# Issuing the write of the maxima into the Q stack from SyncE's queue in place of ScalarE's

## The chip, the cores and the metric

The kernel runs on one core of a Trainium2 chip. The metric is the device time of one execution in microseconds (us), and lower is better.

## The reference

Two transformer layers run over eight sequences (B = 8) of T = 512 tokens with D = 256 channels and H = 16 heads of 16 channels. Layer 0 is a conditioned block with causal attention and an MLP, layer 1 has full attention and no MLP. Cut to what matters here:

```python
# layer 0 (per sequence)
mod = silu(condition) @ Wada + bada                      # shifts, scales, gates
xm = layernorm(x, g1, be1) * (1 + sc_a) + sh_a
scores = einsum('bhqd,bhkd->bhqk', q, k) * hd ** -0.5     # causal mask
x = x + gt_a * (softmax(scores) @ v @ Wproj + bproj)
xm = layernorm(x, g2, be2) * (1 + sc_m) + sh_m
x = x + gt_m * (gelu(xm @ W1 + b1) @ W2 + b2)
# layer 1
h = gamma * ln(x) + beta
energy = einsum('bhqd,bhkd->bhqk', q, k)
out = softmax(energy) / D ** 0.5 @ v
h1 = out @ Wp.T + bp + x
return sln(h1) + h1
```

A softmax needs the maximum of every row of scores before the exponential. The change concerns the way in which these maxima reach the matmul that computes the scores.

## The kernel before

**Scan and attend.** Every attention is done twice over. A *scan* (`s` in the order below; line 806, with the mask at 809) computes one tile of 128 query rows by 512 keys on TensorE (PE) into one of two PSUM banks `SX`, and VectorE (DVE) reduces it to one maximum per row (line 623, into `MX`). An *attend* step (`a` and `p`) computes scores transposed, keys by queries, into three PSUM banks `SC` (line 793, mask at 796); ScalarE (ACT) takes the exponential into `E` (line 500), and PE multiplies it by V into `OP` (line 781). In the transposed layout the maximum can't be a bias of the activation, so it is put into the matmul itself. The stack `QS[layer]` has 96 rows of Q (in six cuts of 16 rows) and three rows more, 96 to 98, that hold minus the row maximum in three bf16 pieces; `KS` has ones there. So the contraction is 99 rows deep and subtracts the maximum.

**The maxima's way.** Sixteen heads are done in halves `a` and `b`, for each of the two layers: the chunks are `max0a`, `max0b`, `max1a`, `max1b`, once per sequence each, 32 in all. In each, GpSimd (POOL) splits eight heads' maxima into three pieces (lines 438 to 444), PE transposes them (line 922), ACT copies the bank to the SBUF tile `NT`, 24 x 512 in bf16 (line 549), and a DMA of 24 KB writes `NT` to rows 96 to 98 of `QS` (line 551). The first attend step of a half, `s` = 0 or `s` = 8, waits on PE for that DMA (line 826, semaphore `max_dma`), and the next copy to `NT` waits for it too.

**Order.** The order is written out by hand. `RING` is a list of pieces that every engine walks through, each doing its own share, and one walk is a *pass*: pass `i` attends layer 0 of sequence `i` and layer 1 of sequence `i - 1`, and scans ahead. Around the four chunks the list reads:

```python
... last0 s pack0 max1a s s v0 s a p recip0 s s a s ...
... up_7 max1b s p s s down_0 hold1 s a ...
... last1 pack1 s q1 s k1 max0a            # end of a pass; the next begins:
recip1 s s v1 s s s s a s s stackq1 s s p s stackk1 s scale1 a s s keep0 ...
... norm_o p s s nm0b a p s s max0b s a s stat_a ...
```

**SyncE (SP)** has no arithmetic; it waits on semaphores and issues DMAs in the order of the list. `pack0` and `pack1` wait for the last output of an attention (`out_act`, set by line 487) and issue five DMAs that gather the sums (`RS`, line 334) and the outputs (`OC`, line 336, four times 128 KB). `recip0` and `recip1` issue the reciprocals' way out and back (lines 342 and 347) and a row load (356 or 360). `stackq` and `stackk` issue six DMAs each (line 383), `keep0` loads the next input (366) and `close1` stores the output (370). Passes 1 to 7 have both `pack0` and `max1a`; pass 0 has no `max1a` and pass 8 no `pack0`.

Of the kernel before, what the change touches and what calls it, by code (L numbers as in the profile page):

```python
# [27 lines left out]
H = 16  # L28
# [8 lines left out]
CUT_ROWS = CUTS * HD  # L37
ALL_ROWS = CUT_ROWS + 3
# [76 lines left out]
def wait(eng, sem, value):  # L115
    if value > 0:
        eng.wait_ge(sem, value)
# [53 lines left out]
def two_layers(nc, x, cond_t, wqkv0, wproj0, w1, w2, wada, wqkv1, wp1, wgb1, vecs, bv1, bp1, out):  # L171
    ctx = ExitStack()
    with ctx:
# [20 lines left out]
        QS = [sb("QS0", [P, H, T], BF16), sb("QS1", [P, H, T], BF16)]  # L194
# [22 lines left out]
        NT = sb("NT", [3 * H // 2, T], BF16)  # L217
# [50 lines left out]
        dense_done = sem("dense_done")  # L268
# [13 lines left out]
        max_dma = [sem("max_dma0"), sem("max_dma1")]  # L282
# [18 lines left out]
        @block.sync  # L301
        def _(sp):

            sp.dma_start(CT[:], cond_t).then_inc(cond_load, 16)
            by_row = wada.rearrange("(k p) n -> p k n", p=P)
            sp.dma_start(WADA[:, :, 0:2 * D], by_row[:, :, 0:2 * D]).then_inc(ada_load, 16)
            sp.dma_start(XIN[:], x[0].rearrange("(t p) d -> p t d", p=P)).then_inc(x_dma, 16)
            sp.dma_start(WQKV[0][:], wqkv0.rearrange("(k p) n -> p k n", p=P)).then_inc(qkv_load[0], 16)
            sp.dma_start(WADA[:, :, 2 * D:6 * D], by_row[:, :, 2 * D:6 * D]).then_inc(mod_load, 16)
            sp.dma_start(WGB, wgb1.rearrange("(k p) n -> p k n", p=P)).then_inc(mod_load, 16)  # L310
            sp.wait_ge(ones_pool, 1)
            for n in range(2):
                sp.dma_start(KS[n][CUT_ROWS:ALL_ROWS, :, :], ONES).then_inc(ones_load, 16)

            def work(at, kind, what, b):
                if kind != "chunk":
                    return
                if what == "v0" and b == 0:
                    sp.dma_start(WP[0][:], wproj0.rearrange("(k p) n -> p k n", p=P)).then_inc(proj_load[0], 16)
                    sp.dma_start(W1[:], w1.rearrange("(k p) n -> p k n", p=P)).then_inc(up_load, 16)  # L320
                    sp.dma_start(W2[:], w2.rearrange("(k p) n -> p k n", p=P)).then_inc(down_load, 16)
                    sp.dma_start(WQKV[1][:], wqkv1.rearrange("(k p) n -> p k n", p=P)).then_inc(qkv_load[1], 16)
                    sp.dma_start(WP[1][:], wp1.rearrange("(k p) n -> p k n", p=P)).then_inc(proj_load[1], 16)
                    sp.dma_start(BV1[:], bv1.unsqueeze(0).to_broadcast([P, D])).then_inc(bias_load, 16)
                    sp.dma_start(BP1[:], bp1.unsqueeze(0).to_broadcast([P, D])).then_inc(bias_load, 16)
                elif what == "rows":
                    sp.wait_ge(set_dve, ROWS_READY)
                    sp.dma_start(rows_dram, ROWS.rearrange("p (r d) -> p r d", d=D)).then_inc(rows_out, 16)
                elif what in ("pack0", "pack1"):

                    wait(sp, out_act, at["group"].at())
                    wait(sp, dense_full, at["dense"].at())
                    wait(sp, recip_dve, at["sums"].at())
                    sp.dma_start(RS[:], OE[HD:P:32, :, :]).then_inc(compact_dma, 16)
                    for j in range(4):
                        sp.dma_start(OC[64 * (j % 2):64 * (j % 2) + 64, j // 2, :],
                                     OE[32 * j:32 * j + HD, :, :]).then_inc(compact_dma, 16)
                elif what in ("recip0", "recip1"):

                    wait(sp, recip_dve, at["sums"].at(1, 1))  # L340
                    wait(sp, spread_dma, at["sums"].at(64))
                    sp.dma_start(sums_dram.rearrange("j g (c n) -> (j g c) n", c=8), RR[:])\
                        .then_inc(recip_dma, 16)
                    wait(sp, recip_dma, at["sums"].at(16, 16))
                    wait(sp, scaled_dve, at["sums"].at())
                    for j in range(4):
                        sp.dma_start(RB[64 * (j % 2):64 * (j % 2) + 64, j // 2, :],
                                     sums_dram[j].unsqueeze(0).to_broadcast([HD, GROUPS, T]))\
                            .then_inc(spread_dma, 16)
                    if what == "recip0":  # L350

                        wait(sp, bias_pool, at["bias"].at())
                        wait(sp, res_dve, at["res"].at())
                        if b == 0:
                            sp.wait_ge(rows_out, 16)
                        sp.dma_start(ROW0[:], rows_dram[bass.ds(b, 1), 0:4, :].to_broadcast([P, 4, D]))\
                            .then_inc(row0_dma, 16)
                    else:
                        wait(sp, close_pool, at["close"].at(3))
                        sp.dma_start(ROW1[:], rows_dram[bass.ds(b, 1), 4:6, :].to_broadcast([P, 2, D]))\  # L360
                            .then_inc(row1_dma, 16)
                elif what == "keep0":

                    wait(sp, keep_dve, at["keep"].at(1, 1))
                    if b + 1 < B:
                        sp.dma_start(XIN[:], x[bass.ds(b + 1, 1)].rearrange("a (t p) d -> p (a t) d", p=P))\
                            .then_inc(x_dma, 16)
                elif what == "close1":
                    wait(sp, close_pool, at["close"].at(3, 3))
                    sp.dma_start(out[bass.ds(b, 1)].rearrange("a (t p) d -> p (a t) d", p=P), OUT[:])\  # L370
                        .then_inc(store_dma, 16)
                elif what in ("stackq0", "stackq1", "stackk0", "stackk1"):
                    n, side = int(what[-1]), "qk".index(what[5])

                    wait(sp, high_act, at["high"].at())
                    if n == 0:
                        wait(sp, cut_pool, at["low"].at())
                    else:
                        wait(sp, cut_dve, at["low1"].at())
                    if side == 0:  # L380
                        wait(sp, pv_done, at["step"].at())
                    for r in range(CUTS):
                        sp.dma_start((QS, KS)[side][n][r:CUT_ROWS:CUTS, :, :],  # L383
                                     PART[:, side, (Q_PARTS, K_PARTS)[side][r], :, :])\
                            .then_inc(stack_dma[n], 16)

            run_passes(work)
            sp.wait_ge(store_dma, 16 * B)

# [83 lines left out]
        def _(act):  # L473
# [15 lines left out]
            def work(at, kind, what, b):  # L489
# [37 lines left out]
                elif what in ("q0", "k0", "q1", "k1"):  # L527
                    side = "qk".index(what[0])

                    wait(act, stack_dma[0], at["stack0"].at(192))  # L530
                    wait(act, stack_dma[1], at["stack1"].at(192))
                    for t in range(2):
                        part = PART[:, side, 0, t, :]
                        if what[1] == "0":
                            ins = a.activation(part, bank(t)[:], ACT.Copy)
                        else:
                            ins = a.activation(part, bank(t)[:], ACT.Identity,
                                               bias=BQK1[:, 2 * side + t:2 * side + t + 1])
                        ins.then_inc(high_act, 1)
                elif what.startswith("up_"):  # L540
                    ht = int(what[-1])
                    a.activation(HID[:, ht, :], bank(0)[:], ACT.Gelu, bias=B1[:, ht:ht + 1])\  # L542
                        .then_inc(dense_done, 1)
                elif what in ("max0a", "max0b", "max1a", "max1b"):
                    n, first = int(what[3]), H // 2 * "ab".index(what[4])
                    psum = bank(0)
                    wait(act, max_dma[0], at["max0"].at(16))
                    wait(act, max_dma[1], at["max1"].at(16))
                    a.activation(NT[:], psum.bitcast(BF16)[0:3 * H // 2, 0:T], ACT.Copy).then_inc(dense_done, 1)  # L549
                    wait(act, dense_done, c.at(1, 1))  # L550
                    act.dma_start(QS[n][CUT_ROWS:ALL_ROWS, first:first + H // 2, :], NT[:]).then_inc(max_dma[n], 16)

            run_passes(work)

# [427 lines left out]
```

## Time and profile before

| | |
|---|---|
| median of 3 runs | 1471.73 us |
| lowest and highest | 1468.3 and 1472.59 us |
| the profiled execution | 1463.25 us |
| its span | 1461.4 us |
| mean granted TensorE clock | 0.939 |
| PE, DVE, ACT, POOL busy | 87%, 59%, 46%, 16% |

The span is what the trace covers; the profiled execution's own time is 1.85 us longer. It was 8.5 us under the median of the other runs. In the profile, SPq and ACTq are DMA-issuing instructions on SyncE's and ScalarE's queues. They don't count as busy time, so an issue on ScalarE shows as idle time of ACT.

### The profile page before, as it was taken

Reading aid. Unit: us, or ns where it says so; the run is one execution under the profiler, and the core shown is the slowest. Engines: PE = TensorE matmul, PEld = TensorE weight load, DVE = VectorE, ACT = ScalarE, POOL = GpSimd, SP = SyncE. Lnnn points to the kernel's source line nnn. Section 1 sums busy time; section 2 is a strip of 40 time slices with the busy share of each in tenths; the row PEclk is TensorE's granted clock in tenths of the full one; section 3 lists DMA queues with packets and bytes.
Section 4 is the critical chain, followed back from the end, with each engine's and each line's share of the span. In section 5 each row is a group of like instructions: output and inputs, shape, how many; then the busy total and the mean of one; then the engine's idle time right before and its main releaser. Section 6 shows DMA issues by size and latency. Waiting matters only on the chain.

```text
span 1461.4 us, 19153 instructions
## 1 busy us (share of the span) xinstructions
PE 1268.9 (87%) x7052; PEld 607.9 (42%) x7052; DVE 857.6 (59%) x1739; ACT 676.5 (46%) x1328; POOL 231.6 (16%) x256
## 2 busy tenths in 40 slices
PE   7586879999889998999899989999899988995871
PEld 5233444445444543454444544354444442442211
DVE  2542367754876468746866478747775577425611
ACT  1053216465456446545546545545546545650360
POOL 3002100210122003300212003200221020202002
PEclk9579889999999999999999999999999999996686
DMA  3503104240514042411524061503323152015002
GB/s 122 163 17 88 44 1 102 47 87 9 133 32 115 2 102 55 102 32 19 137 46 88 1 140 23 126 2 68 88 58 76 16 120 52 2 15 124 1 1 52
DMA packets 57924, 91.61 MB, mean 63 GB/s; under 512 B 10622, under 2 KB 21470, under 8 KB 57830
## 3 DMA queue, kind: packets, MB, share of 16 engines
q1 hardware_dynamic: 56822, 89.57, 27.1%
q8 instruction: 56, 0.92, 0.3%
q10 hardware_dynamic: 1008, 0.81, 0.2%
q14 instruction: 38, 0.31, 0.1%
HBM read 25.46 MB, written 4.77 MB: 21 GB/s over the span
## 4 chain that ended last, share of the span: by engine, by line
PE 59%; DVE 17%; DMA 7%; issue 6%; SPq 5%; ACT 4%; POOL 2%; POOLq 0%; DVEq 0%; ACTq 0%
PE SX L806 11%; PE OP L781 10%; PE DN L863 10%; PE SC L793 10%; DVE MX L623 8%; PE DN L909 8%; PE DN L888 6%; DMA KS<-PART 3%; SPq L383 3%; DMA OC<-OE 2%; DVE STAT L630 2%; PE SX L809 1%; PE DN L876 1%; ACT E L500 1%; DVE XN L670 1%
## 5 line engine op out<-in xcount | busy, mean ns | idle before, releaser
L623 DVE TENSOR_REDUCE MX<-SX 128x1 f32<-128x512 f32 (+3 forms) x1024 | 556.1, 584 | 288.7 <-PE SX L809 197.5
L500 ACT ACTIVATE E<-SC 128x512 f32<-128x512 f32 (+3 forms) x1024 | 469.2, 520 | 370.1 <-PE SC L793 180.8
L806 PE MATMUL SX<-KS,QS 96*128 96x512 bf16 (+3 forms) x1024 | 328.3, 364 | 91.0 <-DVE MX L623 70.2
L793 PE MATMUL SC<-QS,KS 99*128 99x512 bf16 (+3 forms) x1024 | 297.4, 351 | 17.3 <-ACT E L500 9.0
L781 PE MATMUL OP<-E,V 128*32 128x512 f32 (+3 forms) x2048 | 235.4, 531 | 1.1 <-ACT E L500 1.1
L793 PEld LDWEIGHTS SC<-QS,KS 99*128 99x128 bf16 x1024 | 97.2, 98 | 284.2 <-ACT E L500 180.7
L806 PEld LDWEIGHTS SX<-KS,QS 96*128 96x128 bf16 x1024 | 100.0, 99 | 237.9 <-DVE MX L623 162.6
L909 PE MATMUL DN<-XT,W 128*128 128x512 f32 x256 | 123.9, 611 | 2.2 <-ACT HID L542 1.3
L888 PE MATMUL DN<-XT,WQKV 128*128 128x512 f32 x256 | 118.0, 604 | 2.5 <-DVE X L684 1.3
L418 POOL TENSOR_TENSOR RSTD<-VE,HALF 128x4 f32<-128x4 f32 x32 | 32.6, 1018 | 545.5 <-DVE VE L635 545.5
L863 PE MATMUL DN<-W,HID 128*128 128x256 f32 x512 | 117.2, 382 | 0.0
L809 PE MATMUL SX<-CAUSAL,ID 128*128 128x128 bf16 x512 | 109.6, 232 | 0.0
L796 PE MATMUL SC<-CAUSAL_T,ID 128*128 128x128 bf16 x512 | 106.2, 223 | 0.0
L863 PEld LDWEIGHTS DN<-W,HID 128*128 128x128 f32 x512 | 95.1, 190 | 12.7
L863 PE MATMUL DN<-WP,OC 128*128 128x256 f32 x256 | 64.9, 411 | 33.5 <-DVE OC L744 24.3
L549 ACT ACTIVATE NT<-DN 24x512 bf16<-24x512 bf16 x32 | 18.8, 587 | 117.1 <-PE DN L922 110.2
L888 PEld LDWEIGHTS DN<-XT,WQKV 128*128 128x128 f32 x256 | 47.8, 193 | 56.2 <-issue 47.0
L863 PEld LDWEIGHTS DN<-WP,OC 128*128 128x128 f32 x256 | 52.3, 208 | 44.5 <-DVE OC L744 25.9
L781 PEld LDWEIGHTS OP<-E,V 128*32 128x32 f32 x2048 | 40.8, 108 | 66.0 <-issue 40.2
L722 DVE TENSOR_TENSOR TMP<-DN,ROW 128x512 f32<-128x512 f32 x32 | 22.0, 689 | 78.1 <-PE DN L863 76.3
L542 ACT ACTIVATE HID<-DN,VF 128x512 f32<-128x512 f32 x64 | 44.0, 687 | 51.4 <-PE DN L909 51.0
L523 ACT ACTIVATE XT<-DN,FM 128x512 f32<-128x512 f32 x48 | 35.3, 786 | 66.6 <-PE DN L876 66.6
(89 smaller groups left out, 973.2 us busy)
## 6 DMA issues: line engine op xcount, KB each, us to landing
QS<-PART SPq DMA_DIRECT2D x96, 256.0 KB, 5.2
KS<-PART SPq DMA_DIRECT2D x96, 256.0 KB, 7.8
OC<-OE SPq DMA_DIRECT2D x64, 128.0 KB
RB<-recip_sums SPq DMA_DIRECT2D x64, 128.0 KB, 2.6
XIN<-in_x SPq DMA_DIRECT2D x8, 512.0 KB, 9.8
ROW<-row_vectors SPq DMA_DIRECT2D x8, 512.0 KB, 4.0
out<-OUT SPq DMA_DIRECT2D x8, 512.0 KB, 2.9
W<-in_w SPq DMA_DIRECT2D x2, 1024.0 KB, 12.7
```

Source lines behind the costliest of these rows:

```text
L383: sp.dma_start((QS, KS)[side][n][r:CUT_ROWS:CUTS, :, :], PART[:, side, (Q_PARTS, K_PARTS)[side][r], :, :])\
L500: a.activation(E[:, at["step"].index() % 2, j, lo:T], SC[(4 * s + j) % 3][:, lo:T], ACT.Exp, scale=HD ** -0.5 if attend == 0 else 1.0)\
L542: a.activation(HID[:, ht, :], bank(0)[:], ACT.Gelu, bias=B1[:, ht:ht + 1])\
L623: v.reduce_max(MX[:, qt, h:h + 1], SX[at["scan"].index() % 2][:, 0:w], AX.X, negate=True)\
L781: ins = t_.matmul(OP[32 * j:32 * j + 32, lo:T], V[attend][:, kt, h * VW:h * VW + 32], E[:, (at["step"].index() - 1) % 2, j, lo:T], start=k ...
L793: ins = t_.matmul(SC[u % 3][:, lo:T], KS[attend][0:ALL_ROWS, h, kt * P:kt * P + P], QS[attend][0:ALL_ROWS, h, lo:T], start=True, stop=atte ...
L796: ins = t_.matmul(SC[u % 3][:, lo:lo + P], ID16[:], CAUSAL_T[:], start=False, stop=True)
L806: ins = t_.matmul(bank[:, 0:w], QS[layer][0:CUT_ROWS, h, qt * P:qt * P + P], KS[layer][0:CUT_ROWS, h, 0:w], start=True, stop=layer == 1)
L809: ins = t_.matmul(bank[:, qt * P:w], ID16[:], CAUSAL[:], start=False, stop=True)
L863: ins = t_.matmul(psum[:, t % 2 * D:t % 2 * D + D], rows[:, kt, t * P:t * P + P], weights(kt), start=kt == 0, stop=kt == depth - 1)
L888: ins = t_.matmul(psum[:], WQKV[n][:, kt, lo:lo + P], XT[:, kt, :], start=kt == 0, stop=kt == KT - 1)
L909: ins = t_.matmul(psum[:], W1[:, kt, ht * P:ht * P + P], XT[:, kt, :], start=kt == 0, stop=kt == KT - 1)
```

## The change

The DMA from `NT` to `QS` and the wait ahead of it leave ScalarE's branch of the `max` chunks and stand in SyncE's, at the same place of the list. Everything else is untouched.

```diff
@@ SyncE
                     sp.dma_start(out[bass.ds(b, 1)].rearrange("a (t p) d -> p (a t) d", p=P), OUT[:])\
                         .then_inc(store_dma, 16)
+                elif what in ("max0a", "max0b", "max1a", "max1b"):
+                    n, first = int(what[3]), H // 2 * "ab".index(what[4])
+                    wait(sp, dense_done, at["dense"].at(1, 1))
+                    sp.dma_start(QS[n][CUT_ROWS:ALL_ROWS, first:first + H // 2, :], NT[:]).then_inc(max_dma[n], 16)
@@ ScalarE
                     a.activation(NT[:], psum.bitcast(BF16)[0:3 * H // 2, 0:T], ACT.Copy).then_inc(dense_done, 1)
-                    wait(act, dense_done, c.at(1, 1))
-                    act.dma_start(QS[n][CUT_ROWS:ALL_ROWS, first:first + H // 2, :], NT[:]).then_inc(max_dma[n], 16)
```

On SyncE, from the store of one pass to the pair of stack writes in the middle of the next, the kernel before issues (`RS` and `OC` are `pack0`, `recip_sums`, `RB` and `ROW` are `recip0`):

```order
L370 DMA out<-OUT 128x4x256 [waits close_pool]
L334 DMA RS<-OE 128x1x64 [waits recip_dve,dense_full,out_act]
L336 DMA OC<-OE 64x1x512 x4
L342 DMA recip_sums<-RR 128x64 [waits spread_dma,recip_dve]
L347 DMA RB<-recip_sums 64x1x512 [waits scaled_dve,recip_dma]
L347 DMA RB<-recip_sums 64x1x512 x3
L356 DMA ROW<-row_vectors 128x1024 [waits res_dve,bias_pool]
```

and the changed kernel, in the same place:

```order
L366 DMA XIN<-in_x 128x4x256 [waits keep_dve]
L375 DMA QS<-NT 3x8x512 [waits dense_done]
L370 DMA out<-OUT 128x4x256 [waits close_pool]
L334 DMA RS<-OE 128x1x64 [waits recip_dve,dense_full,out_act]
L336 DMA OC<-OE 64x1x512 x4
L375 DMA QS<-NT 3x8x512 [waits dense_done]
L342 DMA recip_sums<-RR 128x64 [waits spread_dma,recip_dve]
L347 DMA RB<-recip_sums 64x1x512 [waits scaled_dve,recip_dma]
```

The first `QS<-NT` there is `max0b`, ahead of the store; the second is `max1a`, and it stands behind the five issues of `pack0` and ahead of the issue of `recip0`. On ScalarE, at `max0a` and the first attend steps behind it, the kernel before has:

```order
L549 ACTIVATE NT<-DN 24x512 [waits max_dma0,dense_full,dense_done]
L551 DMA QS<-NT 3x8x512 [waits dense_done]
L500 ACT_TABLE_LOAD [waits head_full]
L500 ACTIVATE E<-SC 128x512 [waits pv_done]
L500 ACTIVATE E<-SC 128x512 [waits head_full] x3
```

where the changed kernel's ScalarE goes from the copy straight to the exponential.

## Rows read from the trace of the kernel before

**Rows 1.** The page: busy time by engine, and the chain that ended last.

```profile
PE 1268.9 (87%) x7052; PEld 607.9 (42%) x7052; DVE 857.6 (59%) x1739; ACT 676.5 (46%) x1328; POOL 231.6 (16%) x256
...
PE 59%; DVE 17%; DMA 7%; issue 6%; SPq 5%; ACT 4%; POOL 2%; POOLq 0%; DVEq 0%; ACTq 0%
```

**Rows 2.** PE's waits (us in total, times, longest), and line 551's durations (min/median/max ns).

```profile
PE SC L793 <- DMA QS<-NT: 6.2, 7, 2.8
...
L551 ACTq DMA_DIRECT2D QS<-NT x32: 728/742/1363, 77.2 to 1398.7; - x32
```

**Rows 3.** Timeline of `max1a` in pass 3: start, length, engine, line, [idle before].

```profile
588.37 0.60 SPq L334 DMA_DIRECT2D RS<-OE  x1
...
589.01 3.38 SPq L336 DMA_DIRECT2D OC<-OE  x4
...
589.38 0.76 ACTq L551 DMA_DIRECT2D QS<-NT  x1
...
593.14 0.82 PE L793 MATMUL SC<-QS,KS 99*128 99x512 bf16 x3 [0.26 <-DMA QS<-NT]
...
593.63 3.53 ACT L500 ACTIVATE E<-SC 128x512 f32<-128x512 f32 x7 [4.28 <-PE SC L793]
...
595.49 0.55 DVE L741 RECIPROCAL RR<-RS 128x64 f32<-128x64 f32 x1 [1.43 <-DMA OC<-OE]
...
597.23 0.39 PE L806 MATMUL SX<-KS,QS 96*128 96x512 bf16 x1 [0.20 <-DVE MX L623]
...
597.55 1.06 PE L781 MATMUL OP<-E,V 128*32 128x512 f32 x8
```

**Rows 4.** The same place in pass 6, timeline.

```profile
1071.24 3.44 SPq L336 DMA_DIRECT2D OC<-OE  x4
...
1075.23 0.82 PE L793 MATMUL SC<-QS,KS 99*128 99x512 bf16 x3
```

**Rows 5.** Chain of waits in passes 7 and 8: start, length, what.

```profile
1226.02 3.55 DMA QS<-NT
1229.62 1.97 PE SC L793 x4
...
1368.41 2.65 DMA QS<-NT
```

**Rows 6.** SyncE's issues: `KS<-TMP` at the start, `pack0` of pass 0, `recip1` of pass 4.

```profile
3.92 1.72 SPq L313 DMA_DIRECT2D KS<-TMP  x2
...
125.01 3.20 SPq L336 DMA_DIRECT2D OC<-OE  x4
...
691.06 0.33 SPq L342 DMA_DIRECT2D recip_sums<-RR  x1
```

**Rows 7.** The stretches: length, busy time (count) of each engine, granted clock.

```profile
1230.00:1235.00 5.00, 5.00 (x15) 1.28 (x17) 2.50 (x5) 3.64 (x7) 0.00 (x0) 0.50 0.28 38
...
730.00:732.00 2.00, 2.00 (x13) 0.64 (x10) 0.60 (x2) 0.68 (x4) 0.00 (x0) 0.50 0.00 0
```

**Rows 8.** Timeline: a like gap of PE in passes 3 and 4, `pack0` of pass 4.

```profile
569.28 0.39 PE L806 MATMUL SX<-KS,QS 96*128 96x512 bf16 x1 [1.57 <-DVE MX L623]
...
728.59 0.39 PE L806 MATMUL SX<-KS,QS 96*128 96x512 bf16 x1 [1.57 <-DVE MX L623]
...
749.26 0.60 SPq L334 DMA_DIRECT2D RS<-OE  x1
```

**Rows 9.** Timeline at `max1b` and behind the next `max0a`.

```profile
641.73 1.28 ACT L500 ACT_TABLE_LOAD   x1 [0.79 <-ACT NT L549]
...
645.58 0.81 PE L793 MATMUL SC<-QS,KS 99*128 99x512 bf16 x3
...
694.77 1.57 ACT L500 ACTIVATE E<-SC 128x512 f32<-128x512 f32 x3 [5.57 <-PE SC L796]
```

**Rows 10.** Chain of waits at `max0b` of pass 3.

```profile
716.01 0.69 DVE MX L623
716.71 1.32 DVE STAT L630 x4
```

## The prediction, made before the changed kernel ran

> **What bounds the kernel now.** I read the page first. PE is busy for 87% of the span, and PE's pieces are 59% of the chain that ended last, DVE's 17%; ScalarE, from which the change takes work, has 4% of it and its queue nothing [rows 1]. So the question is not how much issuing ScalarE is spared, but whether PE gets its operands sooner or later. Next I read PE's waits and the moved instruction itself. PE waits for this very DMA seven times, 6.2 us in all, the longest 2.8 us; the issue takes 742 ns of ScalarE, 32 times [rows 2]. So the transfer already arrives just in time somewhere. The timeline says where: at `max1a`, where the first attend step of layer 1 stands three scans and a projection behind the maxima.
>
> In pass 3 [rows 3] SyncE begins `pack0` at 588.37 (one issue of 0.60 us) and issues the four `OC` transfers from 589.01 to 592.39. ScalarE issues the maxima in the midst of them, at 589.38. PE is free at 592.88 and starts its first score matmul at 593.14, after 0.26 us of waiting for `QS<-NT`. There is no slack: whatever the DMA loses here beyond that, PE loses as well. In pass 6 the distances are the same within 0.2 us (last `OC` issue done at 1074.68, PE at 1075.23) [rows 4], and passes 1 to 6 repeat the pattern, six times.
>
> **What moves, and the main cost.** The copy to `NT` (line 549) stays, and so does its time. The wait and the DMA go to SyncE behind whatever SyncE does at that place of the list. Three of the four sites are free of cost, the fourth is not.
>
> *max0b, max1b, max0a* (24 of the 32). SyncE's new wait has the output store, `pack1` and `recip1` queued behind it. The copy is finished before each of them is due: behind `max0a` ScalarE has nothing to do from 689.20 (694.77 less 5.57 of idle [rows 9]), so the maxima are copied by then, and SyncE's next issue comes at 691.06 [rows 6]; an issue of 0.86 us fits between. 0.86 us is my price for it on SyncE, half of 1.72 us for the two `KS<-TMP` transfers, which also write three partitions [rows 6]; ScalarE's own 0.74 us is the other bound. Either way the DMA leaves at the same moment as before, so it lands as before.
>
> What ScalarE gains there: 0.74 us, 24 times. At `max1b` it loads its table at 640.95 in place of 641.73, but PE's next three score matmuls run without a wait for it [rows 9]. At `max0b` the chain runs through DVE's scans and statistics [rows 10]. At `max0a` ScalarE idles 5.57 us, waiting for PE [rows 9]. Gain 0, with 0.7 us a site as the outer bound, which is a rival below.
>
> *max1a in passes 1 to 7.* Here SyncE comes to the maxima only behind the five issues of `pack0`. Without ScalarE's DMA beside it the four `OC` issues took 3.20 us in pass 0 [rows 6] where they take 3.38 now, so they end at 592.21 and the maxima's issue starts at 592.25, 2.87 us later than ScalarE's 589.38. How long then until they land? The trace has two prices from the start of the issue: 2.65 us in pass 8, with no `pack0` about, and 3.55 us in pass 7, beside it [rows 5]. That gives 594.90 and 595.80. The new DMA also follows `OC` on SyncE's queue, and `OC` lands just before the reciprocal at 595.49 [rows 3], 0.2 us sooner after the change. I take 595.6, a little behind `OC` and between the bounds. PE then starts at 595.65 in place of 593.14, **2.5 us late**, and its gap grows from 0.26 to 2.8 us.
>
> Part of this comes back. Now DVE's reciprocal at 595.49 falls into the scans, and PE waits for DVE afterwards (0.20 us at 597.23), so that from the start of the scores to the first `OP` matmul 4.41 us pass [rows 3]. With the later start the reciprocal is over when the scans begin, and ScalarE sets the pace: exponentials 0.50 us apart (3.53 us for seven), the first 0.49 us behind the scores; the third score matmul of the next step needs four of them, so 2.6 us; two scans, 0.2 us each; and 0.32 us to `OP`, as from 597.23 to 597.55: 3.4 us. So 1.0 us is absorbed and 1.5 us is left. From there the work is PE's again. **Six passes: 9.0 us.**
>
> *Pass 7.* It has fewer scans, and PE already stands still for 2.81 us; the chain goes through this DMA, which lands at 1229.57 [rows 5]. It comes 2.5 us later and nothing catches it: **2.5 us**.
>
> **The clock.** A gap of 2.8 us in PE may cost more than itself. In pass 7, behind such a gap, TensorE's granted clock was 0.50 (1.2 GHz) from 1230 to 1235 [rows 7]. Elsewhere a gap of 1.57 us before a scan comes back in pass after pass. In pass 3 the clock stayed full, and from the end of the gap (569.28) to `pack0` (588.37 [rows 3]) it is 19.09 us; in pass 4 the clock fell to 0.50 behind it [rows 7], and from 728.59 to 749.26 it is 20.67 us [rows 8]. So one fall costs 1.6 us, and even 1.57 us of standing still brought it about in one of these two passes. The new gap is longer, but dense work stands ahead of it. I take a fall in four of the six passes: **6.3 us**; none and six are the bounds, 0 and 9.5 us.
>
> **The sum.** 9.0 + 2.5 + 6.3 = 17.8 us, on the profiled execution's 1463.25 us: 1481.0 us. The other runs had a median of 1471.73 us, 8.5 us more; added to that, **1489.5 us**, 1.2% slower. I give the time against the median.
>
> **Rivals.**
> *The clock stays up.* Everything as above without the falls: +11.5 us, 1483. For it: the clock also stayed full behind pass 3's gap of 1.57 us, and 16 dense projection matmuls stand just ahead of the new one. Against: pass 7.
>
> *The order of issue costs nothing.* The maxima land as early as before, or what they lose is all made up by DVE and the scans. 0 to +3 us, 1472 to 1475. For it: 1.0 us of absorption can be read, and SyncE's issues could be quicker alone. Against: five issues of SyncE (0.60 + 3.20 us and their gaps) stand ahead of it with 0.26 us of slack. The Trainium skill ("DMA: Bandwidth & Descriptors", issuing engines are not separate DMA queues) says just this: all DMAs run on the same 16 engines whoever issues them, and another issuer saves only the sequencer's time, which is usually small. That would make it +0. Here the issuing of `pack0`, 3.8 us, is longer than the maxima's whole flight of 2.65 us in pass 8.
>
> *Faster, through ScalarE.* At `max0b` and `max1b` ScalarE stands between two exponentials, and the issue holds them up by 0.74 us. If PE were bound by them there, 16 x 0.74 = 12 us would come back, more than the late `max1a` takes if absorption is at its best: 12 less 7 is -5 us, 1467. It decides where PE waits for `E` behind the copy. Against: PE runs unhindered at 645.58 and DVE has the chain at 716.01 [rows 9, 10].
>
> *Worse.* The maxima queue behind `OC` for their whole 3.55 us and more, nothing is absorbed, every pass loses its clock: 6 x 3.0 + 3.0 + 9.5 = +30 us, 1502.
>
> That the change does not do what it says is not open: the order of issue is fixed by the list, and the changed SyncE has the DMA behind `OC`.
>
> **How the numbers follow.** Forecast 0.66; clock stays up (none or one fall) 0.18; nothing lost 0.07; faster 0.04; worse 0.05. Bounds of the forecast: landing at 594.90 leaves 1.8 - 1.0 = 0.8 us a pass, 4.8 + 1.8 us, and no fall: +7; landing at 595.80 with 0.7 us absorbed leaves 2.0 us, 12.0 + 2.7 + 9.5 us: +24. That is 1479 to 1496; I widen it to 1477 and 1499 for the rivals next to it. About 0.3% (4.4 us) is what a measurement of this kernel can tell from no change. Faster by more than that: 0.04; within it: 0.07; slower: 0.89.
>
> **What would show it.** In the changed profile: at `max1a` of passes 1 to 6 SyncE's `QS<-NT` starts about 0.05 us behind the last `OC` issue, which ends 0.2 us sooner; PE's wait for it is 2.5 to 3 us; PE's total of waiting for `QS<-NT` goes from 6.2 to some 25 us; the time from the first score matmul to `OP` falls to 3.4 us where the clock is full; the granted clock shows 0.50 in some of these places. At the other three sites nothing moves. I am wrong if PE's waits there stay under 1 us, if the lost time is made up before `proj0`, or if the passes get shorter at `max0b` or `max1b`.

## The result, and the profile after

| | before | changed |
|---|---|---|
| median | 1471.73 us (5 runs, 1468.06 to 1472.67) | 1489.24 us (5 runs, 1488.08 to 1491.51) |
| profiled execution | 1463.25 us | 1491.51 us |
| its span | 1461.4 us | 1489.7 us |
| mean granted TensorE clock | 0.939 | 0.923 |

The ratio is 1.0128, with an interval of 1.011 to 1.0146: the change costs 17.5 us. The two profiled executions are 28.3 us apart, more than the medians. The one of before was a quick one: later runs of the same kernel lie between 1463.85 us, at a granted clock of 0.940, and 1478.73 us, at 0.928. A longer run of it goes with a lower granted clock, and a single trace has its own count of clock falls. So the medians measure the change, and the traces tell where it sits.

The page of the changed kernel: the chain that ended last, and below it the moved instruction and PE's waits for it (us in total, times, longest).

```profile
PE 60%; DVE 15%; DMA 7%; issue 6%; SPq 6%; ACT 4%; POOL 1%; POOLq 0%; DVEq 0%; ACTq 0%
...
PE SX L808 11%; PE OP L783 10%; PE SC L795 10%; PE DN L865 10%; PE DN L911 8%; DVE MX L625 7%; PE DN L890 6%; DMA KS<-PART 4%; SPq L387 3%; DMA QS<-NT 2%; DVE STAT L632 2%; SPq L336 2%; ACT E L504 1%; PE SX L811 1%; PE DN L878 1%
```

```profile
L375 SPq DMA_DIRECT2D QS<-NT x32: 750/780/802, 78.0 to 1425.9; - x32
...
PEld SC L795 <- DMA QS<-NT: 30.4, 11, 5.9
PE SC L795 <- DMA QS<-NT: 25.5, 10, 5.6
```

PE's waiting for the maxima went from 6.2 us [rows 2] to 25.5 us, and `DMA QS<-NT` is now a named part of the chain. An issue takes 780 ns on SyncE against 742 ns on ScalarE. The place is the predicted one: the DMA starts 2.80 to 3.00 us behind the end of the copy to `NT` at `max1a` of passes 1 to 7, and at most 0.07 us behind it at the 25 other places. The timeline of `max1a` in pass 3, the counterpart of [rows 3]:

```profile
598.36 0.61 SPq L334 DMA_DIRECT2D RS<-OE  x1
...
598.75 0.59 ACT L553 ACTIVATE NT<-DN 24x512 bf16<-24x512 bf16 x1 [0.41 <-PE DN L924]
599.01 3.08 SPq L336 DMA_DIRECT2D OC<-OE  x4
...
602.14 0.80 SPq L375 DMA_DIRECT2D QS<-NT  x1
...
605.38 0.55 DVE L743 RECIPROCAL RR<-RS 128x64 f32<-128x64 f32 x1 [1.33 <-DMA OC<-OE]
605.71 1.97 PE L795 MATMUL SC<-QS,KS 99*128 99x512 bf16 x4 [2.84 <-DMA QS<-NT]
...
610.60 1.93 PE L783 MATMUL OP<-E,V 128*32 128x512 f32 x8
```

The copy to `NT` is over at 599.34, and its DMA leaves at 602.14, 0.05 us behind the last `OC` issue. PE begins its scores 7.35 us behind the start of `pack0`, where it was 4.77 us before (593.14 less 588.37): 2.58 us later. The chain of waits at the same place:

```profile
601.30 0.80 SPq L336
602.09 0.04 issue
602.14 3.53 DMA QS<-NT
605.67 0.05 issue
605.71 1.97 PE SC L795 x4
```

And the clock of the stretch behind it, in the view by stretches (length, busy time and count of PE, PEld, DVE, ACT, POOL, then granted clock, DMA share, GB/s):

```profile
606.00:612.00 6.00, 6.00 (x19) 1.40 (x17) 2.58 (x4) 3.64 (x7) 0.00 (x0) 0.50 0.42 129
```

The clock falls behind the gap of every one of passes 1 to 6. In pass 7 PE waits 5.57 us (1254.16), 2.76 us more than the 2.81 us that it waited there before. At the other sites PE's waits for the maxima come to 2.8 us in both traces. Behind `max1b` ScalarE does load its table at once, and PE's three score matmuls at 659.48 run without a wait as before:

```profile
654.86 1.28 ACT L504 ACT_TABLE_LOAD   x1
654.86 0.77 SPq L375 DMA_DIRECT2D QS<-NT  x1
...
659.48 0.81 PE L795 MATMUL SC<-QS,KS 99*128 99x512 bf16 x3
```

### The profile page after: what moved, and what is told of

Same layout as the page of the kernel before. It is cut to its first block, busy times and chain, and to the rows that moved or that the text cites. A ratio compares the mean times of both kernels' runs of the same rounds, so it can differ in the third digit from the quotient of the medians.

```text
span 1489.7 us, 19153 instructions
## 1 busy us (share of the span) xinstructions
PE 1284.6 (86%) x7052; PEld 612.8 (41%) x7052; DVE 860.6 (58%) x1739; ACT 677.1 (45%) x1328; POOL 229.4 (15%) x256
## 3 DMA queue, kind: packets, MB, share of 16 engines
HBM read 25.46 MB, written 4.77 MB: 20 GB/s over the span
## 4 chain that ended last, share of the span: by engine, by line
PE 60%; DVE 15%; DMA 7%; issue 6%; SPq 6%; ACT 4%; POOL 1%; POOLq 0%; DVEq 0%; ACTq 0%
PE SX L808 11%; PE OP L783 10%; PE SC L795 10%; PE DN L865 10%; PE DN L911 8%; DVE MX L625 7%; PE DN L890 6%; DMA KS<-PART 4%; SPq L387 3%; DMA QS<-NT 2%; DVE STAT L632 2%; SPq L336 2%; ACT E L504 1%; PE SX L811 1%; PE DN L878 1%
## 5 line engine op out<-in xcount | busy, mean ns | idle before, releaser
L808 PE MATMUL SX<-KS,QS 96*128 96x512 bf16 (+3 forms) x1024 | 334.6, 371 | 85.3 <-DVE MX L625 64.9
L795 PE MATMUL SC<-QS,KS 99*128 99x512 bf16 (+3 forms) x1024 | 301.2, 358 | 35.6 <-DMA QS<-NT 25.5
L783 PE MATMUL OP<-E,V 128*32 128x512 f32 (+3 forms) x2048 | 240.9, 543 | 1.1 <-ACT E L504 1.1
```

The source lines that it names most:

```text
L783: ins = t_.matmul(OP[32 * j:32 * j + 32, lo:T], V[attend][:, kt, h * VW:h * VW + 32], E[:, (at["step"].index() - 1) % 2, j, lo:T], start=k ...
L795: ins = t_.matmul(SC[u % 3][:, lo:T], KS[attend][0:ALL_ROWS, h, kt * P:kt * P + P], QS[attend][0:ALL_ROWS, h, lo:T], start=True, stop=atte ...
L808: ins = t_.matmul(bank[:, 0:w], QS[layer][0:CUT_ROWS, h, qt * P:qt * P + P], KS[layer][0:CUT_ROWS, h, 0:w], start=True, stop=layer == 1)
```

## The experiments

**Theory.** The whole cost arises at `max1a` of passes 1 to 7, since its DMA stands behind `pack0` on SyncE's queue; it is partly PE's standing still and partly the fall of the clock behind it. **Rivals:** the other 24 sites matter (in either direction); issuing from SyncE is slow by itself, whatever its place; the clock has no part.

### One site alone, and the other three

Only `max1a` moved; `what` is the chunk's name, and the other three stay on ScalarE:

```diff
-                elif what in ("max0a", "max0b", "max1a", "max1b"):
+                elif what in ('max1a',):
@@ ScalarE
+                    if what not in ('max1a',):
+                        wait(act, dense_done, c.at(1, 1))
+                        act.dma_start(QS[n][CUT_ROWS:ALL_ROWS, first:first + H // 2, :], NT[:]).then_inc(max_dma[n], 16)
```

> Only max1a is issued by SyncE; the other three sites stay on ScalarE. Theory (the whole cost is the eight max1a issues behind pack0): the time of the changed kernel, 1489 us, +17 to +18 on before, PE waiting 2.7 to 2.9 us for QS<-NT in passes 1 to 6 and 5.6 us in pass 7. Rival (the other sites carry some of it, as SyncE's issue is 0.80 us or the three have a later landing): clearly less than +17, for example +10. Rival (ScalarE's freed time at the other sites had hidden part of a larger cost): more, above +20.

(Of the eight `max1a`, seven stand behind a `pack0`; pass 8 has none.) Measured: 1489.98 us, ratio 1.0135 (1.0111 to 1.0159) to 1470.13 us before.

The complement, with `('max0a', 'max0b', 'max1b')` in both places:

> The complement: max0a, max0b and max1b are issued by SyncE, max1a by ScalarE. Theory: no change, 1470 to 1473 us, PE's wait for QS<-NT at max1a 0.2 to 0.3 us as in the kernel before. Rival (ScalarE's 0.74 us at 24 places are worth something): down to 1460. Rival (SyncE's issue or its wait costs at these places): above 1475.

Measured: 1471.18 us, ratio 1.0002 (0.9986 to 1.0019). PE's wait for `QS<-NT`, first with `max1a` alone on SyncE, then with the other three:

```profile
PE SC L798 <- DMA QS<-NT: 25.5, 9, 5.6
```

```profile
PE SC L798 <- DMA QS<-NT: 6.5, 8, 2.9
```

The first kernel has the whole cost, the second none. What SyncE's issuing costs at the other sites and what ScalarE's 0.74 us bring there come to nothing together, within the interval (2 us down to 3 us up).

### The same DMA first on SyncE's queue

In passes 1 to 7 `max1a` is issued inside `pack0`, behind `AHEAD` of its five issues; here `AHEAD` is 0. `maxima_out` is the wait and the DMA of the change, as a function.

```diff
+                    early = what == "pack0" and b > 0
+                    if early and AHEAD == 0:
+                        maxima_out(at, "max1a")
                     sp.dma_start(RS[:], OE[HD:P:32, :, :]).then_inc(compact_dma, 16)
                     for j in range(4):
+                        if early and AHEAD == j + 1:
+                            maxima_out(at, "max1a")
                         sp.dma_start(OC[64 * (j % 2):64 * (j % 2) + 64, j // 2, :],
```

> As the changed kernel, but SyncE issues max1a ahead of the five issues of pack0 (passes 1 to 7) instead of behind them. If the queue of SyncE is what delays the maxima, they land 2.7 us after an issue at the old time and PE never waits for them; pack0 begins 1.8 us later, the reciprocal too (596.9 to 597.3 in place of 595.5, in the time of pass 3 of before), and what DVE and PE wait for it grows by about 1 us: 1472 to 1479 us. If instead issuing from SyncE is slow by itself, whatever its place, PE still waits over 2 us for QS<-NT and the time stays near 1489.

Measured: 1491.97 us, ratio 1.0152 (1.0125 to 1.0179). The half on SyncE holds: the maxima leave at 596.65 and PE starts at 599.92 without a wait. The time doesn't, and I had put it far too low. What was lost came back in the second chain that hangs on this queue:

```profile
596.65 0.77 SPq L319 DMA_DIRECT2D QS<-NT  x1
...
598.12 3.22 SPq L347 DMA_DIRECT2D OC<-OE  x4
...
599.92 0.81 PE L804 MATMUL SC<-QS,KS 99*128 99x512 bf16 x3
...
604.46 0.55 DVE L752 RECIPROCAL RR<-RS 128x64 f32<-128x64 f32 x1 [3.21 <-DMA OC<-OE]
...
605.62 0.39 PE L817 MATMUL SX<-KS,QS 96*128 96x512 bf16 x1 [2.71 <-DVE MX L634]
```

SyncE has to wait for the copy before it can begin `pack0`, `OC` lands late, DVE stands at the reciprocal for 3.21 us with two scans behind it, and PE waits 2.71 us for a free scan bank. The gap has moved behind the scores and is as long as the one of the changed kernel; the clock falls behind it as well. "About 1 us more" in the expectation priced the delay of the reciprocal at less than its length and left out that the clock falls behind such a gap too: here it did in all six of passes 1 to 6.

### The clock: filling the gap

In passes 1 to 7 extra matmuls on constants keep PE busy ahead of the wait; their results are overwritten.

```diff
                     if s % (STEPS // 2) == 0:
+                        if attend == 1 and s == 0 and b < B - 1:
+                            for _ in range(6):
+                                t_.matmul(SC[0][:], ID32[:], WQKV[0][:, 0, 0:T], start=True, stop=True)
 
                         wait(pe, max_dma
```

> The changed kernel with six extra matmuls (128x512, f32, some 0.43 us each, into an idle PSUM bank, results unused) on PE just ahead of its wait for the maxima of layer 1 in passes 1 to 7. They fill 2.6 us of the 2.85 us in which PE stood still. If the fall of the granted clock costs 1.6 to 2.4 us a pass, as passes 2 and 3 suggest, six falls go away and 8 to 12 us come back: 1477 to 1481 us. If only the standing still itself costs, nothing comes back: 1489 or slightly more.

Measured: 1488.9 us, ratio 1.014 (1.0108 to 1.0172). The forecast (1477 to 1481) missed, as the size of a matmul was wrong in it:

```profile
601.27 5.31 PE L829 MATMUL SC<-WQKV,ID 128*128 128x512 f32 x12
...
606.42 0.81 PE L795 MATMUL SC<-QS,KS 99*128 99x512 bf16 x3
```

The six f32 matmuls take 5.1 us, nearly twice the gap, and each shows as two instructions. So this kernel stands still no longer and never loses its clock at `max1a`, yet it delays the scores by 4.7 us. Two effects cancel, the clock kept and the scores later still, and the run by itself decides nothing on the clock. With `range(3)`:

> As the kernel with six extra matmuls, with three. There the six took 5.1 us (0.86 us each, not 0.43) and PE began its scores 4.7 us later than before instead of 2.5, so its clock stayed full and its passes were still 4.0 us longer. Three take 2.6 us and end before the maxima land, so that PE starts where the changed kernel starts. If the fall of the clock costs 1.6 to 2.4 us a pass, passes 1 to 6 take 161.2 to 161.8 us each in place of 162.2 to 164, the granted clock stays at full speed there, and the time is 1479 to 1484 us. If the clock has no part, 1489.

Measured: **1482.0 us**, ratio 1.0074 (1.0055 to 1.0094), as forecast.

```profile
599.32 2.74 PE L829 MATMUL SC<-WQKV,ID 128*128 128x512 f32 x6
...
602.28 0.82 PE L795 MATMUL SC<-QS,KS 99*128 99x512 bf16 x3 [0.22 <-DMA QS<-NT]
...
605.73 1.06 PE L783 MATMUL OP<-E,V 128*32 128x512 f32 x8
```

```profile
602.00:608.00 6.00, 5.36 (x26) 1.49 (x25) 3.76 (x7) 4.27 (x9) 0.00 (x0) 1.00 0.31 98
```

The scores start when they do in the changed kernel, 7.31 us behind the start of `pack0` where it is 7.35 there, and behind them only the clock differs: full here, half there. In the medians that is worth 7.2 us against the changed kernel's 1489.24, or 6.1 us if each is first compared with the kernel before that ran beside it (17.5 less 11.4 us). The rest, 11.4 us over 1470.62, is the lateness itself. The two ratios' intervals don't touch, so the rival without the clock is out.

The forecast of full clock in all of passes 1 to 6 held at `max1a`, but not everywhere: at the recurring gap of 1.6 us [rows 8] the clock fell in three of these passes, against one in the changed kernel and two in the kernel before. The stretches from `pack0` of passes 3, 5 and 6 to the next `pack0` are free of it in this trace and in the changed kernel's. They take 161.67, 161.02 and 155.44 us here (the first from 594.97 to 756.64) and 163.29, 163.72 and 158.03 us there (the first from 598.36 to 761.65): 1.6, 2.7 and 2.6 us for one fall each. In pass 7 three matmuls fill only part of the wait, a gap of 3.00 us is left, and the clock falls there.

### How many issues may stand ahead

`AHEAD = 2`, behind the sums and one `OC`:

> All maxima on SyncE, max1a between the first and the second OC issue of pack0 in passes 1 to 7 (behind two issues, ahead of three). In the time of pass 3 of before it starts at 589.8, 0.45 us later than from ScalarE, lands at 593.3, and OC ends 0.6 us later. Theory (two chains hang on SyncE's queue at this place, the maxima to PE's scores and OC to DVE's reciprocal, and each issue ahead of either costs its own length): both chains lose about 0.5 us, +0.6 to 0.9 us a pass, 1474 to 1478 us. Rival (whichever leaves SyncE second loses far more than its delay, since PE's clock falls at any gap): near 1485.

`AHEAD = 4`:

> The same with max1a behind four issues of pack0, ahead of its last. It starts 0.8 us earlier than in the changed kernel, so PE's wait falls from 2.85 to 2.0 us, while OC lands 0.8 us later. Theory (delays add up, each at its own length, and clock falls get rarer with shorter gaps): 1480 to 1487 us, between the one behind two issues and the changed kernel.

`AHEAD = 1`:

> All maxima on SyncE, max1a behind one issue of pack0 (the sums) and ahead of the four OC issues. In the time of pass 3 of before SyncE has to wait for the copy until 589.4, so the OC issues start 1.2 us later than before and DVE's reciprocal comes 0.7 to 1.0 us later; the maxima land at 592.1, in time. Theory (OC's chain has the smaller slack on this side): PE's gap behind the reciprocal grows from 0.7 to about 1.8 us a pass, 1474 to 1482 us, the clock falling in some passes. Rival (only the maxima's landing counts): 1470.

| issues of `pack0` ahead | median us | ratio (interval) | longer wait of PE in pass 3 |
|---|---|---|---|
| 0 | 1491.97 | 1.0152 (1.0125 to 1.0179) | 2.71, for DVE |
| 1 | 1490.34 | 1.0131 (1.0111 to 1.0151) | 2.22, for DVE |
| 2 | 1470.8 | 1.0003 (0.9985 to 1.002) | 1.13, for DVE |
| 4 | 1481.47 | 1.0076 (1.0053 to 1.0098) | 1.78, for the maxima |
| 5 (the change) | 1489.24 | 1.0128 (1.011 to 1.0146) | 2.84, for the maxima |

With four issues ahead the forecast held. With two it was 3 us too high and with one 8 us too low. Three were not tried. In pass 3 with two ahead, then with one:

```profile
589.35 0.62 SPq L347 DMA_DIRECT2D OC<-OE  x1
...
590.35 0.78 SPq L319 DMA_DIRECT2D QS<-NT  x1
...
591.18 1.88 SPq L347 DMA_DIRECT2D OC<-OE  x3
...
593.23 0.82 PE L804 MATMUL SC<-QS,KS 99*128 99x512 bf16 x3
...
596.20 0.55 DVE L752 RECIPROCAL RR<-RS 128x64 f32<-128x64 f32 x1 [1.82 <-DMA OC<-OE]
...
597.35 0.39 PE L817 MATMUL SX<-KS,QS 96*128 96x512 bf16 x1 [1.13 <-DVE MX L634]
```

```profile
595.00 0.76 SPq L319 DMA_DIRECT2D QS<-NT  x1
...
596.13 3.27 SPq L347 DMA_DIRECT2D OC<-OE  x4
...
602.40 0.55 DVE L752 RECIPROCAL RR<-RS 128x64 f32<-128x64 f32 x1 [2.72 <-DMA OC<-OE]
...
603.56 0.39 PE L817 MATMUL SX<-KS,QS 96*128 96x512 bf16 x1 [2.22 <-DVE MX L634]
```

With two ahead the maxima fly for at most 2.9 us and PE doesn't wait for them in this pass; the three `OC` issues behind them take 1.88 us, and the reciprocal comes 7.51 us behind the start of `pack0` (588.69), where it was 7.12 us before. PE loses a little in its scans and wins its 0.26 us of waiting at the scores. With one ahead SyncE stands at the copy and then issues the maxima, so the first `OC` is issued at 596.13 only. The reciprocal comes 8.40 us behind the start of `pack0` (594.00), and PE's gap is 2.22 us. The clocks behind the gap, with two ahead and with one:

```profile
596.00:602.00 6.00, 4.67 (x27) 1.14 (x27) 4.77 (x8) 3.42 (x7) 0.00 (x0) 1.00 0.32 79
```

```profile
606.00:608.00 2.00, 2.00 (x6) 0.76 (x5) 1.22 (x2) 0.90 (x2) 0.00 (x0) 0.50 0.63 193
```

With two ahead it fell in none of the six passes behind this gap, with one in five. So the loss isn't in proportion to the delay: one place of the queue costs 19.5 us. That the clock is a good part of it is argued from these falls; no run here holds the clock up with one issue ahead.

The stretch from `pack0` of pass 1 to `pack0` of pass 7 in each trace, in the view by stretches (before, changed, three extra matmuls, two ahead):

```profile
269.42:1225.02 955.60, 893.19 (x5218) 435.66 (x5218) 635.47 (x1276) 506.59 (x992) 165.81 (x177) 1.00 0.30 66
```

```profile
271.17:1246.80 975.63, 903.36 (x5218) 437.75 (x5218) 637.38 (x1276) 507.36 (x992) 164.68 (x177) 0.98 0.29 65
```

```profile
269.46:1236.11 966.65, 907.61 (x5254) 442.33 (x5254) 642.38 (x1276) 506.44 (x992) 166.38 (x177) 0.99 0.29 65
```

```profile
269.06:1224.13 955.07, 890.32 (x5218) 435.22 (x5218) 635.59 (x1276) 506.63 (x992) 165.95 (x177) 1.00 0.30 66
```

It holds six of the seven late sites: +20.0 us in the changed kernel, +11.1 us with the clock held up at `max1a`, -0.5 us with two issues ahead. Another 2.8 us of the 28.3 us between the traces are pass 7's longer wait. The rest stands ahead of pass 1 and behind that wait, and is no cost of the change: from `pack0` of pass 7 to the end the trace of before takes 236.4 us and that of two issues ahead 239.8 us.

### A version that beats both

DVE's wait for `OC` suggests that the reciprocal comes too early in the list.

```diff
-    v0 s a p recip0 s s a s s p s s a s p s s scale0 stackq0 k0 a s proj0 p s a stackk0 s p s norm_m a p
+    v0 s a p s s recip0 a s s p s s a s p s s scale0 stackq0 k0 a s proj0 p s a stackk0 s p s norm_m a p
```

On the kernel before:

> The kernel before (maxima on ScalarE) with recip0 two scans later in the list. DVE then no longer stands at OC's landing before it reduces two scans that are ready, and PE's 0.5 and 0.2 us of waiting for DVE go away: 0.5 to 0.7 us in each of seven passes, 1465 to 1468 us. Rival: the later reciprocal comes back at scale0 and proj0 (its round trip over DRAM takes 7 us), no gain or a loss, 1470 or above.

Measured: 1468.65 us, ratio 0.999 (0.9974 to 1.0007), which can't be told from no change and is just above the forecast. On the kernel with the maxima on SyncE behind two issues:

> All maxima on SyncE, max1a behind two issues of pack0, and recip0 two scans later in the list. With max1a there PE waits 1.1 and 0.2 us behind the reciprocal for DVE, more than the 0.7 us of the kernel before, so the later reciprocal should spare more here: 0.5 to 1.0 us a pass, 1464 to 1468 us, under both kernels. Rival (as the later reciprocal on the kernel before brought 2 us at most, the time comes back at scale0 and proj0): 1468 to 1471.

Measured: **1466.97 us**, ratio 0.9967 (0.9953 to 0.9981) to 1472.08 us before, as forecast.

```profile
596.82 1.29 DVE L634 TENSOR_REDUCE MX<-SX 128x1 f32<-128x512 f32 x2 [0.64 <-PE SX L817]
...
598.02 0.54 DVE L752 RECIPROCAL RR<-RS 128x64 f32<-128x64 f32 x1
598.48 1.22 DVE L634 TENSOR_REDUCE MX<-SX 128x1 f32<-128x512 f32 x2
598.48 1.06 PE L792 MATMUL OP<-E,V 128*32 128x512 f32 x8
```

DVE reduces its two scans and then finds `OC` there. From the scores (595.03) to `OP` (598.48) it is 3.45 us, where it was 4.41 us before. This version is faster than both kernels by 5 and 22 us. Issuing from SyncE is not bad in itself, then: with its place in the queue chosen, it is free, and with the reciprocal moved as well the kernel gains 0.3%. Whether ScalarE issuing with the later reciprocal is really slower than this one stays open, as their intervals overlap between 0.9974 and 0.9981.

## Why the prediction was right

Forecast 1489.5 us, measured 1489.24. The mechanism is the predicted one, but such closeness is partly luck: the clock's term was wrong in its count and its size, and the base hid it.

- **Where.** `max1a` in passes 1 to 7, the other 24 sites free, ScalarE's gain nothing: shown by the two complementary runs (+19.9 and +1.1 us). One slip in the rows: the `max0b` of [rows 10] is that of pass 4, not of pass 3; the argument is the same in each pass.
- **The lateness.** Scores 2.5 us late forecast, 2.58 measured; PE's gap 2.8 forecast, 2.84 measured. In pass 3 `OC` took 3.08 us for its four issues and not 3.20, the maxima flew 3.53 us and not 3.35; the two errors offset each other.
- **What is absorbed.** From the scores to `OP` 3.4 us forecast at full clock; 3.45 us measured with three extra matmuls. The lateness without the clock was forecast at 9.0 + 2.5 = 11.5 us; the run with the clock held up at `max1a` of passes 1 to 6 has 11.4 us.
- **The clock.** Four falls in six passes at 1.6 us were forecast, 6.3 us. The step that missed is the count: it fell in all six. The size missed too: in five of the six it stayed at half for longer than behind the 1.57 us gap of [rows 8], as pass 7's row had hinted, and the three falls that can be read alone cost 1.6, 2.7 and 2.6 us. Six at such sizes are 10 us or more, an estimate for a trace. In the medians the term is 6.1 to 7.2 us all the same. Part of this may be falls at other places, whose number differs from trace to trace; a later run of the kernel before at its median, 1470.62 us, has a granted clock of 0.935, its trace 0.939. No run here separates them.
- **Pass 7.** 2.5 us forecast, 2.76 us measured at the start of the scores.
- **Base.** The sum was made on the profiled execution and added to the median. On the trace alone it would have given 1481.0 us, under the measured time by 8 us; the profiled execution of before turned out to be quicker than every later run of its kernel (the lowest has 1463.85 us). So the base was well chosen, and it also let a clock term that was too small for the traces fit the medians.

The rival "the clock stays up" (+11.5 us) is nearly what the run with three extra matmuls built, and it came out at +11.4 us. The rival by the Trainium skill ("DMA: Bandwidth & Descriptors", issuing engines are not separate DMA queues), that another issuer changes only the sequencer's time, is right as far as it goes, as the kernel with two issues ahead shows (ratio 1.0003). Its "usually small" holds for one issue here, 0.6 to 0.8 us beside a flight of 2.65 us. It does not hold for the five in a row that stand ahead of the maxima, 3.8 us; waiting behind them is what starts the cost.

## What to carry to other kernels

When a DMA goes to another engine's queue, list what that engine issues just ahead of it and behind it, and compare the length of those issues (0.6 to 0.8 us each here) with the slack of each transfer's consumer, on both sides; the freed engine's time is worth nothing if that engine was waiting anyway. Two urgent chains on one queue can have a good order with a narrow margin: here one issue fewer ahead was worth 19.5 us, and two more 10.7 us. When a change opens a gap in TensorE's work, look at the granted clock behind it in the trace: in this kernel the falls behind gaps of 2.7 to 2.9 us added over half as much again to the cost of the lateness.

## What was not expected of the hardware

- The flight of the same 24 KB transfer, from the start of its issue until PE goes on, was 2.65 us alone [rows 5], at most 2.9 us between two `OC` transfers, and 3.53 us behind all four.
- The four `OC` issues took 3.35 to 3.52 us beside ScalarE's DMA in passes 1 to 7 of the kernel before, and 3.08 to 3.26 us at the same places without it, although the two engines issue on queues of their own.
- An f32 matmul of 128x512 with a 128-row weight takes 0.86 us at full clock and shows as two instructions, so the 0.43 us between two records is half of one.
- In passes 1 to 6 of these traces the clock fell behind none of the six gaps of PE of 0.6 to 1.4 us (two issues ahead), five of six of 1.9 to 2.6 us (one ahead), five of six of 1.75 to 2.15 us (four ahead) and all six of 2.7 to 2.9 us (the change). Behind the recurring gap of 1.6 us [rows 8] it fell in two of five passes before, in one of five in the changed kernel, in three of five with three extra matmuls, and in five of five in the one that beats both. So the length of the gap alone did not decide it.
